# Offset attention: both sums of the interleaved norm on GpSimd, and ScalarE's copy of the mixture ahead of the second quad's exponentials

**Profiler page.** The page is one execution under the profiler, slowest core; times in us unless marked ns, Lnnn a source line. Parts: engine busy times, 40 slices in busy tenths (PEclk is TensorE's granted clock), DMA queues, the critical chain, the costliest instruction groups (busy, mean ns, idle before and its releaser), DMA issues. The chain is left out here.

```text
span 1601.4 us, 34040 instructions
## 1 busy us (share of the span) xinstructions
PE 1470.3 (92%) x13186; PEld 953.4 (60%) x13186; DVE 917.1 (57%) x1984; ACT 785.3 (49%) x1575; POOL 427.1 (27%) x414
## 2 busy tenths in 40 slices
PE   8899999889999999999899999999877898799975
PEld 3345545445556666666655999999544566556642
DVE  4577887812376667766332211111275899688858
ACT  4365555533335555565431222222345778576766
POOL 0033333322100000000058100000550666455622
PEclk9999999979999999999799999999999899899978
DMA  8000000020020000000251899998278734000001
GB/s 277 1 1 1 1 1 2 1 82 1 0 73 22 21 22 21 14 21 2 63 206 54 302 327 326 327 324 291 80 196 219 156 86 110 13 13 14 2 1 46
DMA packets 147024, 148.79 MB, mean 93 GB/s; under 512 B 69890, under 2 KB 134338, under 8 KB 146866
## 3 DMA queue, kind: packets, MB, share of 16 engines
q1 hardware_dynamic: 143794, 139.29, 28.2%
q0 software_dynamic: 3072, 7.34, 1.5%
HBM read 119.08 MB, written 27.53 MB: 92 GB/s over the span
## 5 line engine op out<-in xcount | busy, mean ns | idle before, releaser
L1043 DVE CUSTOM_DVE_ANT_0 fold_part<-psum,masked 112x439 f32<-112x439 f32 x256 | 142.9, 610 | 58.9 <-PE psum L882 58.9
L2720 DVE TENSOR_TENSOR masked<-masked 128x512 f32<-128x512 f32 x70 | 49.8, 711 | 200.9 <-ACT masked L2622 200.9
L980 ACT ACTIVATE f_hidden<-psum,key_mask 125x448 f32<-125x448 f32 x192 | 107.9, 638 | 52.7 <-PE psum L902 52.7
L2563 PEld LDWEIGHTS psum<-mix_xb,mix_up 128*128 128x128 f32 x1120 | 130.6, 192 | 2.1 <-issue 0.4
L2563 PE MATMUL psum<-mix_xb,mix_up 128*128 128x128 f32 x1120 | 130.7, 275 | 0.0
L2573 PE MATMUL psum<-mix_down,masked 128*128 128x256 f32 x560 | 127.0, 380 | 0.1
L1616 PE MATMUL psum<-fold_full,hT 128*112 128x512 f32 x256 | 113.8, 597 | 3.0 <-DVE fold_part L2033 3.0
L2231 POOL TENSOR_TENSOR fold_part<-fold_part,a_rden 112x896 f32<-112x896 f32 x32 | 53.8, 1701 | 229.5 <-DVE a_rden L2081 229.5
L2573 PEld LDWEIGHTS psum<-mix_down,masked 128*128 128x128 f32 x560 | 103.5, 190 | 13.4 <-DVE masked L2720 0.4
L1648 PE MATMUL psum<-ident,second_result 112*112 112x112 f32 x512 | 73.1, 275 | 19.7 <-ACT masked L1878 10.8
L2622 ACT ACTIVATE masked<-psum 128x512 f32<-128x512 f32 x70 | 41.8, 598 | 97.0 <-PE psum L2563 97.0
(11 more groups left out here) (359 smaller groups left out, 3111.3 us busy)
## 6 DMA issues: line engine op xcount, KB each, us to landing
mix_up<-in_moe_up SPq DMA_DIRECT2D x35, 1024.0 KB, 5.3
mix_down<-in_moe_down SPq DMA_DIRECT2D x35, 1024.0 KB, 7.7
offset_rows<-join_rows SPq DMA_DIRECT2D x16, 784.0 KB, 5.3
hrow<-offset_rows SPq DMA_DIRECT2D x16, 784.0 KB, 5.6
x_ctx<-in_ctxT SPq DMA_DIRECT2D x16, 375.0 KB, 3.2
slots_x<-masked SPq DMA_DIRECT2D x1, 4480.0 KB, 21.2
mix_rows<-slots_x SPq DMA_DIRECT2D x35, 128.0 KB, 2.7
slots_y<-mix_result SPq DMA_DIRECT2D x35, 128.0 KB, 2.8
```

The costliest lines, as they stand in the source:

```text
L980: nc.scalar.activation(probs[0:rows, 4 * (c % 2) + r], psum[0:rows, bank("tile", n, 4 * c + r), 0:G].rearrange("p (k t) -> p k t", k=4), A ...
L1043: nc.vector.tensor_tensor_reduce(unused[:, at], psum[0:T, at, 0:KEYS], masked[0:T, n * KEYS:(n + 1) * KEYS], -1.0, -3.0 * NEG, ALU.add, AL ...
L2563: mm = nc.tensor.matmul(psum[:, 2 * u + half, m * BLOCK:(m + 1) * BLOCK], e_up[:, w, c, (half * H4 + m) * P:(half * H4 + m + 1) * P], xb[: ...
```

**Old kernel.**

- time, median of 3 runs: 1605.12 us (1604.8 to 1605.85)
- profiled execution, its own time: 1603.25 us
- its span: 1601.4 us
- mean granted TensorE clock: 0.96 of full speed
- busy over the whole span: PE 92%, PEld 60%, DVE 57%, ACT 49%, POOL 27%
- busy in 1280 to 1300 us, inside the offset attention: PE 18.78, DVE 19.07, ACT 15.91, POOL 13.47 us; clock 1.00
- busy in 1300 to 1320 us, inside it: PE 17.37, DVE 17.70, ACT 16.08, POOL 12.56 us; clock 0.83

**Task.**

```python
x = x + _L1_attn_ref(_layernorm(x), ...)
x = x + _L1_xattn_ref(_layernorm(x), ctx, ctx, ...)   # its norm begins during the attention above

def _L1_attn_ref(x, ...):
    q, k, v = heads of x @ qkv_w.T + qkv_b             # 16 heads of 16
    qs = einsum('bhnd,od->bhno', q, scale_embed)
    for i, o in enumerate(OFFSETS):                     # 0..32, 48, 64, 96, ...
        lg = sum(q * shift(k, o)) * inv * (1 + qs[..., i]) + pos_bias[i]
        lg = where(pos >= o, lg, -1e30)
    p = softmax(logits)                                 # over the offsets
    out = sum_i p[..., i] * shift(v, o_i) * if_gain
    gate = sigmoid(x @ gate_w.T + gate_b)
    return (out * gate) @ out_w.T + out_b

def _layernorm(x):
    return (x - mean(x)) / sqrt(var(x) + 1e-5)
```

**Change tried.** ScalarE copies the mixture of batch n-1 after the exponentials of quad 0 (and, where due, the squares or the inverse root of the norm), ahead of those of quad 1; it did so after both. The two sums of the interleaved norm (over the halves of x, and over the halves of the squares) go from VectorE to GpSimd, where they stand at the end of the iteration, behind the gate. GpSimd's sum over x waits for the same addition to x that VectorE's waited for.

```diff
@@ ScalarE
                     exps(n, 0)
                     beside.act_square(act, n)
                     beside.act_invert(act, n, 6)
+                    if before:
+                        copy_mix(n - 1)
                     exps(n, 1)
...
-                if before and n < NB:
+                if before and n < NB and not offset:
                     copy_mix(n - 1)
@@ VectorE
                 if last and now and offset:
                     add_output(n - 2)
-                    beside.dve_pair_now(dve, n)
...
                 beside.dve_scale(dve, n)
                 if n >= NB:
                     add_of_last(n - 2)
-                if offset and beside.sums(n):
-                    dve.wait_ge(*added.after(At(n - 2)))
-                    beside.dve_sum(dve, n)
@@ GpSimd
-                if not offset:
-                    beside.pool_pair(pool, n)
-                if n and beside.sums(n) and not offset:
-                    pool.wait_ge(*added.after(At(n - 3 if offset else (n - 3) // 2)))
+                beside.pool_pair(pool, n)
+                if n and beside.sums(n):
+                    pool.wait_ge(*added.after(At(n - 2 if offset else (n - 3) // 2)))
                     beside.pool_sum(pool, n)
```

**Effect.** Change in run time: -0.46%.

| | before | after |
|---|---|---|
| time, median | 1605.12 us (1603.25 to 1609.9, 5 runs) | 1598.85 us (1593.36 to 1601.14, 5 runs) |
| ratio, after to before | | 0.9954, 95% interval 0.9934 to 0.9975 |
| profiled execution, its own time | 1603.25 us | 1598.85 us |
| its span | 1601.4 us | 1597.0 us |
| mean granted TensorE clock | 0.96 | 0.963 |

The kernel after is 6.3 us faster. The two spans differ by 4.4 us, but that is not the figure to explain: the offset attention began 2.1 us earlier in the second one, before any changed instruction had run. What answers to the change is the stage itself, which is 4.1 us shorter in these two executions.

What follows compares the result with a forecast made beforehand. The prediction took VectorE to set the pace in the offset attention. It summed 4.7 us for the copy and 2.3 us for the sums to 7.0 us, from 1605.1 to 1598 us, range 1594 to 1602.5 us.

Steps and rivals of the forecast that it cites:

- VectorE sets the pace and its wait for the copy goes: Offset attention, 1280 to 1300 us: VectorE busy 19.07 of 20 us; its 6.5 us wait for ScalarE's mixture copy goes.
- TensorE stands close behind and takes back 1.8 us: Nine offset-attention iterations with a projection: TensorE's scores end just before VectorE multiplies, so 0.2 us each, 1.8 us, is deducted.
- The copy's term: Mixture copy one quad earlier in the offset attention: 6.5 us of wait less 1.8 us, a gain of 4.7 us.
- The sums' term: Norm's two sums, 0.62 us each, three times, moved from VectorE to GpSimd: 2.3 of 3.7 us gained.
- The rival on the other side, near 1609 us: GpSimd's sums delay VectorE's additions, TensorE's variance wait grows about 2 us, clock falls: three times 3 us lost; slower 0.06.

**Why the total came out near the forecast, and which of its two terms failed.**

**The main cause of the 6.3 us is the earlier copy.** With ScalarE's copy of the mixture alone ahead of the second quad's exponentials, and both sums left on VectorE, the kernel took 1599.18 us (12 executions) against 1605.23 us (30), ratio 0.9957 (0.9939 to 0.9974), where the whole change has 0.9954 (0.9934 to 0.9975). With both sums alone on GpSimd the ratio was 1.0012 (0.9993 to 1.003). So the measured gain is the copy's, and the sums bring none of it.

**VectorE sets the pace and its wait for the copy goes: right.** VectorE's wait for the copy inside the loop fell from 6.5 us to 0.3 us with the copy alone. When, in the kernel before, TensorE's projections in nine iterations ran over half of the features only, the time did not fall (ratio 1.001, 0.9991 to 1.0029), though at a clock that was lower over the whole span (0.9582 in the mean of 10 executions against 0.9599 in 30).

**TensorE stands close behind and takes back 1.8 us: the mechanism was right, the size was not.** VectorE's waits for TensorE rose from 1.8 to 5.1 us with the copy alone, 3.3 us, because VectorE now arrives ahead of both the output and the scores where a projection is due. Halving the projections in the changed kernel brought these waits from 6.3 down to 1.8 us and shortened twelve iterations by 4.0 us. Over eight iterations that ran at full clock with and without either edit, halving was worth 0.65 us without the change and 3.0 us with it.

**The copy's term, forecast as 4.7 us (the wait of 6.5 us less 1.8 us): inside the measured interval, but not made up as forecast.** By the times it is 6.9 us (1605.23 us times 0.0043; 4.2 to 9.8 us by the interval), and its stage was 7.2 us shorter. Only part of that was gained at the same clock. An iteration is measured here from its first score multiplication to that of the next; over the twelve that ran at about the same clock before and with the copy alone (1 to 7, 9 to 12 and 14; iteration 1 at 0.69 and 0.68, the others at 1.00) the lengths fall from 102.0 to 99.6 us, 2.4 us. Of the rest, 2.6 us lie in iterations 8 and 13, where TensorE's granted clock was 0.66 and 0.80 in the kernel before and 1.00 with the copy alone, and 2.3 us in the end of the stage (clock 0.83 and 0.89). In iteration 8 about 1.0 us is the wait and not the clock, since iteration 12, with the same work and full clock in both kernels, went from 9.37 to 8.38 us; in the same way about 0.2 us of iteration 13 are not the clock. So some 3.5 us of the stage's 7.2 us were gained at the same clock, less than the 4.7 us forecast, as TensorE took back more than its 1.8 us. Not all of that is the exchange of waits: VectorE's bias additions also became shorter with the copy alone, from 20.7 to 19.7 us (the longest from 1.07 to 0.64 us).

The forecast had no term for the clock, and the clock is part of the gain. Over the whole span it was 0.9630 in the mean of 12 executions with the copy alone and 0.9599 in 30 of the kernel before. The missing clock times the length is 5 us more in the kernel before (0.0031 times 1600 us). By the same product iteration 8 of the kernel before lost 3.4 us and was 0.64 us longer than iteration 12 with the same work, and iteration 13 lost 1.7 us and was 0.75 us longer than iteration 9. By that, an estimate, the clock is worth 1 to 2 us of the copy's 6.9 us.

**The sums' term, forecast as 2.3 of 3.7 us: wrong.** This is the step that failed: the six additions were taken to lie all on VectorE's path, and GpSimd's later sums to cost only 1.4 us of that. VectorE did lose six additions of 0.62 us, GpSimd had the room, and a sum took 1.15 us there, less than the 1.27 us reckoned with. But each moved sum lengthened the iteration after the one that it relieved. The sum over x stands at the end of iterations 6, 10 and 14, the sum of squares at the end of 7, 11 and 15. Against the copy alone at full clock, the sum over x took 0.19 us off iteration 6, since VectorE then waited 0.39 us for the scores, and added 0.25 us to iteration 7, where a bias addition took 0.89 instead of 0.64 us. The sum of squares took 0.65 us off iteration 7 and added 1.13 us to iteration 8. In iterations 6 to 8 the whole change is 0.58 us longer than the copy alone (26.19 against 25.61 us).

The 1.13 us follow the end of the sum of squares. Counted from the start of iteration 7 it ended 0.6 us later on GpSimd than on VectorE (9.60 instead of 9.00 us), and TensorE, which makes the variance from it ahead of turning (transposing) the next probabilities, waited 1.7 instead of 1.1 us. ScalarE's inverse root and its copy of the mixture stand behind that turning, and VectorE's join behind the copy. So the 0.65 us that VectorE saved in iteration 7 only made it arrive early at this chain. In iteration 8 VectorE's first bias addition took 1.36 instead of 0.61 us, while GpSimd ran the sum (1.13 us) and the normalisation (0.66 us) back to back, and it still waited 0.39 us for the copy. That longer addition seems to lie inside the wait and not to set the length. No run shortens it by itself, but with the sums alone on GpSimd, at full clock, the same addition of iteration 12 grew by 0.43 us only, while the sum ended 0.91 us later and the iteration became 0.92 us longer.

The Trainium skill has a rule for such a pair, in "SBUF — State Buffer", section "SBUF: two separate sides": a VectorE operation with two SBUF inputs and a GpSimd operation that reads SBUF take a shared port pair in turn, and the loser is blocked for the whole instruction. The trace agrees as far as it goes: VectorE's addition of two SBUF operands began beside GpSimd's sum and ended 0.48 us after the GpSimd operation behind that sum had, while the multiplications with an operand in PSUM kept their 614 ns in the mean (611 before).

**The rival on the other side, near 1609 us: its first half happened, the time did not follow.** It said that GpSimd's sums would hold up VectorE's own additions, which they did (22.1 us for the 32 bias additions, 19.7 us with the copy alone, 20.7 us before). It also said that TensorE's wait for the variance would grow by 2 us each time; that wait stayed at 1.7 to 1.8 us, since VectorE had made the second sum late too, behind the join and the addition to x. Beside the copy alone, where it is 1.1 us, it grew by 0.6 us. Nor is there a sign of a lower clock: over the whole span it is 0.964 in the mean of the 5 executions with the change, and 0.96 in the profiled execution before.

The total, 1598 us forecast and 1598.85 us measured, is thus in part luck. The 2.3 us of the sums are not there. The copy's term is 2.2 us under the middle of its measured interval, which reaches from 4.2 to 9.8 us and so holds the forecast's 4.7 us; but the iterations at the same clock show some 3.5 us of it, and part of the rest came with the clock, for which the forecast had no term.

**What stays open.** Why the clock is higher with the earlier copy is not shown. That it is higher is seen in many executions (12 and 30), but where the falls lie in the stage only in the profiled ones. The loop with the copy behind both quads (the kernel before, the sums alone, the kernel before with halved projections) had one to three iterations with a fall after the first two; the copy alone and the copy with either single sum had none, but the whole change had one and the change with halved projections had two. TensorE's wait for the second sum does not decide it by itself: a wait of 1.8 us lay in iteration 8 of the kernel before, where the clock fell, and one of 1.7 us in iteration 8 with the copy and the second sum moved, where it did not. The time of the end of the stage, 2.3 us shorter with the copy alone at a clock of 0.89 instead of 0.83, is not explained.

**What to carry to other kernels.**

An engine that is freed of a wait gains only up to the next engine behind it: read how long that one would still be busy at that point, in each kind of iteration, before counting the wait as gain. Work moved from VectorE to GpSimd is not paid for by its length on GpSimd but by how much later its result comes for the engine that waits for it: here a sum that ended 0.6 us later held up TensorE, then ScalarE, then VectorE's next join, and used up what VectorE had saved. Two GpSimd operations back to back also doubled a VectorE addition beside them; a longer instruction costs its length only where no later wait takes it in. To judge changes of a microsecond in a kernel of 1600 us, compare the lengths of iterations at the same granted clock, which repeated within hundredths, and not spans, which differed by 8 us at the start of the stage. A change of the clock is outside such a comparison and has to be read from many executions.

**What the runs showed of the hardware that was not expected.**

The first multiplication of the offset attention lay anywhere from 1233.46 to 1241.72 us of the span in eight executions whose instructions up to there are the same, which is more than the change is worth. A fall of the granted clock lengthened the iteration in which it lay: in the kernel before, iteration 8 took 10.01 us at 0.66 and iteration 12, with the same work, 9.37 us at 1.00; in the kernel after, iteration 12 took 10.34 us at 0.83 and iteration 8 took 9.50 us at 1.00. With the halved projections in the kernel before, where TensorE had less to do, the clock was not higher but lower: 0.9582 over the whole span in the mean of 10 executions (0.955 to 0.960), against 0.9599 in 30 with the full projections. In its profiled execution the stretch from n = 1 to the next attention ran at 0.91 in the mean and took 149.73 us, 2.1 us more than with the full projections.
